# Second attention: two maps per step in row halves of the array, and a shorter chain of small operations in the first projections

**Trace summary.** The page is one execution under the profiler, slowest core; times in us unless marked ns, Lnnn a source line. Parts: engine busy times, 40 slices in busy tenths (PEclk is TensorE's granted clock), DMA queues, the critical chain, the costliest instruction groups (busy, mean ns, idle before and its releaser), DMA issues.

```text
span 929.7 us, 12962 instructions
## 1 busy us (share of the span) xinstructions
PE 773.6 (83%) x4156; PEld 470.1 (51%) x4156; DVE 528.6 (57%) x1372; ACT 415.7 (45%) x851; POOL 391.8 (42%) x430
## 2 busy tenths in 40 slices
PE   6864678868979999983889999988985889999990
PEld 4532233645667887862433333323323568788770
DVE  5895878753224444423578888886845224444431
ACT  3255687233203232344457777774783213323330
POOL 0254000037715767673222222231156544676663
PEclk9996799977989999995989999999998799999995
DMA  8926759923436888754635554321024255897856
GB/s 261 316 96 147 229 107 263 310 66 120 146 125 147 190 192 173 157 91 106 157 71 121 105 95 86 61 47 23 2 80 149 101 163 126 182 210 157 175 104 160
DMA packets 154267, 130.61 MB, mean 140 GB/s; under 512 B 50456, under 2 KB 150360, under 8 KB 153944
## 3 DMA queue, kind: packets, MB, share of 16 engines
q1 hardware_dynamic: 131160, 102.96, 42.9%
q0 software_dynamic: 23040, 26.83, 14.3%
HBM read 78.54 MB, written 55.16 MB: 144 GB/s over the span
## 4 chain that ended last, share of the span: by engine, by line
PE 59%; DVE 10%; issue 8%; POOL 7%; DMA 7%; ACT 5%; SPq 3%; POOLq 0%; ACTq 0%; DVEq 0%
PE PS L811 18%; PE PS L942 6%; POOL xbuf L1947 6%; PE PS L1000 6%; PE PS L926 6%; PE PS L840 6%; PE PS L846 3%; PE PS L801 3%; PE PS L483 2%; PE PS L578 2%; SPq L324 1%; DVE nm L1428 1%; DMA stack_mem<-parts 1%; DMA parts<-W 1%; SPq L313 1%
## 5 line engine op out<-in xcount | busy, mean ns | idle before, releaser
L811 PE MATMUL PS<-stack_mem,W 128*112 128x256 f32 (+1 forms) x768 | 184.5, 384 | 0.0
L1428 DVE TENSOR_REDUCE nm<-PS 128x1 f32<-128x512 f32 x256 | 162.3, 683 | 34.2 <-PE PS L926 33.7
L1847 ACT ACTIVATE e_mem<-PS 128x512 f32<-128x512 f32 x256 | 139.2, 600 | 55.9 <-PE PS L1000 55.2
L811 PEld LDWEIGHTS PS<-stack_mem,W 128*112 128x112 f32 (+1 forms) x768 | 132.5, 182 | 30.6 <-issue 9.9
L1947 POOL DMA_INDIRECT xbuf<-W,idx x96 | 94.2, 982 | 91.1 <-DVE W L1344 62.2
L1372 DVE COPY stack_mem<-PS 128x512 f32<-128x512 f32 x64 | 44.3, 692 | 122.1 <-PE PS L801 122.1
L926 PE MATMUL PS<-stack_mem 96*128 96x512 bf16 x256 | 97.0, 386 | 11.4 <-DVE nm L1428 4.3
L1000 PE MATMUL PS<-stack_mem 99*128 99x512 bf16 x256 | 96.9, 384 | 2.8 <-ACT e_mem L1847 2.2
L1751 ACT ACTIVATE stack_mem<-PS,meta_w 128x256 f32<-128x256 f32 x128 | 50.3, 474 | 95.8 <-PE PS L846 90.7
L1759 ACT ACTIVATE e_mem<-PS 64x256 f32<-64x256 f32 x64 | 24.1, 377 | 124.7 <-PE PS L811 124.7
L1960 POOL DMA_INDIRECT y0a<-stack_mem,meta_i x32 | 49.6, 1551 | 53.6 <-ACT stack_mem L1751 48.4
(11 more groups left out here) (214 smaller groups left out, 1238.9 us busy)
## 6 DMA issues: line engine op xcount, KB each, us to landing
stack_mem<-xbuf SPq DMA_DIRECT2D x64, 289.0 KB, 4.4
xbuf<-empty SPq DMA_DIRECT2D x2, 4624.0 KB, 26.4
parts<-W SPq DMA_DIRECT2D x64, 128.0 KB
stack_mem<-w_dram SPq DMA_DIRECT2D x128, 64.0 KB
stack_mem<-parts SPq DMA_DIRECT2D x32, 192.0 KB
stack_mem<-parts SPq DMA_DIRECT2D x64, 96.0 KB
stack_mem<-w_dram SPq DMA_DIRECT2D x64, 88.0 KB
W<-w_dram SPq DMA_DIRECT2D x1, 3080.0 KB, 15.2
```

What stands on the lines that cost most here:

```text
L811: last = mm(PS[0:width, 2 + 2 * (e % 2) + x, to:to + CAP], weights(e, c, lo, width), XBT[e % 2][:, c, :], start=(c == 0), stop=(c == C - 1))
L1428: v.tensor_reduce(nm[:, w % 2, x // MU, x % MU:x % MU + 1], PS[:, row_bank(z), :], AX_X, ALU.max, negate=True).then_inc(S["u1_maxed"], 1)
L1847: act_fn(E[j % 2][:, m, :], PS[:, y % 3, :], ACT.Exp, scale=SCALE1).then_inc(S["u1_exp"], 1)
```

**Old kernel.**

| what | value |
|---|---|
| time, median of 3 runs | 932.14 us (926.99 to 933.23) |
| the profiled execution: time, span | 931.83 us, 929.7 us |
| busy, share of span | PE 83%, DVE 57%, ACT 45%, POOL 42% |
| 62 to 80 us (first projections): busy of 18.00 us | PE 6.13, DVE 16.32, ACT 10.25, POOL 10.46 |
| 560 to 600 us (loop of the second attention): busy of 40.00 us | PE 39.94, DVE 35.62, ACT 29.92, POOL 10.25; granted clock 1.00 |
| the loop in the chain of waits | first score at 479.44 us, last copy of an output ends at 696.60 us |

**Reference program.**

```python
# first attention, before the scores: rope on q and k, then a layer norm over the 16 elements of each head
m = mean(x); v = var(x); (x - m) * rsqrt(v + eps) * scale + bias
# second attention: 16 heads, two maps of 8 dimensions each
p1 = softmax(einsum('bthd,bshd->bhts', q1, k1) * scaling)
p2 = softmax(einsum('bthd,bshd->bhts', q2, k2) * scaling)
attn = p1 @ v - lambda_full * (p2 @ v)
```

**Change tried.** In the second attention a step handles two maps. The stack of a pair holds one map in partitions 0 to 63 and the other in 64 to 127, so a step is two matmuls of 64 rows, one for each half, into two neighbouring banks. The maximum is no longer in the stack: two more matmuls, with a fixed 0/1 matrix `pick` as weights and the turned maxima `MR` as the moving operand, add it to the scores in PSUM. The DMA that wrote the maxima into the stack is gone. The maximum and the exponential take both banks in one instruction. Scores, row scores and the side work of the other batch share one ring of three bank pairs, in the order of a table made at build time; row scores run 14 pairs ahead. A unit's stack is loaded by 12 DMAs instead of 6, of the same bytes together.

In the first projections ScalarE scales the sums to means and takes sqrt(sum/16 + eps) in one activation; VectorE keeps the sums and the reciprocal. In the first FFN the first normalisation comes before the statistics of the last tiles, and the matmuls that keep the clock up are placed elsewhere.

```diff
+        KH = [... .rearrange("p (m t) -> p m t", m=2) for r in range(4)]   # QH likewise; MR: 2 buffers
-        AHEAD = 28
+        AHEAD = 14
+        PAIRS = 8
+        def ring_table():
+            place, free, last = {}, {}, {}
+            def take_pair(key, r, sem_value):
+                place[key], free[key] = r, last.get(r)
+                last[r] = sem_value
+            for z in range(AHEAD):
+                take_pair(("row", z), 1 + z % 2, ("u1_maxed", z + 1))
+            turns = [0, 1, 2] if AHEAD % 2 == 0 else [0, 2, 1]
+            for y in range(PAIRS * UNITS):
+                uses = [(("score", y), ("u1_exp", y + 1))]
+                if y + AHEAD < PAIRS * UNITS:
+                    uses.append((("row", y + AHEAD), ("u1_maxed", y + AHEAD + 1)))
...
+                for key, sem_value in uses:
+                    take_pair(key, turns[0], sem_value)
+                    turns = turns[1:] if key == "route" else turns[1:] + turns[:1]
...
# TensorE, second attention
+                def ring(key):
+                    if RING_FREE[key]:
+                        pe.wait_ge(S[RING_FREE[key][0]], RING_FREE[key][1])
+                    return 2 * RING[key]
                 def row_scores(z):
...
-                    mm(PS[:, row_bank(z), :], QS[slot][0:96, x % MU, x // MU * P:(x // MU + 1) * P], KS[slot][0:96, x % MU, :],
-                       start=True, stop=True).then_inc(S["u1_max"], 1)
+                    bank = ring(("row", z))
+                    for h in range(2):
+                        last = mm(PS[:, bank + h, :], QH[slot][half(h), x, i * P:(i + 1) * P], KH[slot][half(h), x, :],
+                                  start=True, stop=True)
+                    last.then_inc(S["u1_max"], 1)
+                def scores(u, j, x):
+                    y = PAIRS * u + 2 * j + x
+                    bank = ring(("score", y))
+                    for h in range(2):
+                        mm(PS[:, bank + h, :], KH[u % 4][half(h), x, j * P:(j + 1) * P], QH[u % 4][half(h), x, :],
+                           start=True, stop=False)
+                    for h in range(2):
+                        last = mm(PS[:, bank + h, :], pick[half(h), x, :], MR[u % 2][half(h), :], start=False, stop=True)
+                    last.then_inc(S["u1_scores"], 1)
# TensorE, the unit
-                        for m in range(MU):
-                            y = 16 * u + 4 * j + m
-                            if y >= 3:
-                                pe.wait_ge(S["u1_exp"], y - 2)
-                            mm(PS[:, y % 3, :], KS[u % 4][0:99, m, j * P:(j + 1) * P], QS[u % 4][0:99, m, :],
-                               start=True, stop=True).then_inc(S["u1_scores"], 1)
-                            if y + AHEAD < 16 * UNITS:
+                        for x in range(2):
+                            y = PAIRS * u + 2 * j + x
+                            scores(u, j, x)
+                            if y + AHEAD < PAIRS * UNITS:
                                 row_scores(y + AHEAD)
# VectorE, ScalarE
-                    v.tensor_reduce(nm[:, w % 2, x // MU, x % MU:x % MU + 1], PS[:, row_bank(z), :], AX_X, ALU.max, negate=True)
+                    v.tensor_reduce(nm[:, w % 2, i, x::2], PS[:, bank:bank + 2, :], AX_X, ALU.max, negate=True)
-                            act_fn(E[j % 2][:, m, :], PS[:, y % 3, :], ACT.Exp, scale=SCALE1)
+                            act_fn(E[j % 2][:, x::2, :], PS[:, bank:bank + 2, :], ACT.Exp, scale=SCALE1)
# first projections, VectorE
-                        ch.link(v.tensor_reduce(hs1[:, r, :], Y4[t % 4]..., AX_X, ALU.add))
-                        v.tensor_scalar(hs2[:, r, :], hs1[:, r, :], 1.0 / HD, None, ALU.mult).then_inc(S["a0_mean"], 1)
+                        v.tensor_reduce(hs1[:, r, :], Y4[t % 4]..., AX_X, ALU.add).then_inc(S["a0_total"], 1)
...
-                        ch.link(v.tensor_scalar(hs3[:, r, :], hs3[:, r, :], 1.0 / HD, EPS, ALU.mult, ALU.add))
-                        v.reciprocal(hs3[:, r, :], hs3[:, r, :]).then_inc(S["a0_var"], 1)
+                    ch.link(v.reciprocal(hs4[:, t % 2, :], hs4[:, t % 2, :]))     # now in scale(t), before the product
# first projections, ScalarE
+                        act_fn(hs2[:, t % 2, :], hs1[:, t % 2, :], ACT.Copy, scale=1.0 / HD).then_inc(S["a0_mean"], 1)
-                        act_fn(hs4[:, t % 2, :], hs3[:, t % 2, :], ACT.Sqrt).then_inc(S["a0_rstd"], 1)
+                    act_fn(hs4[:, t % 2, :], hs3[:, t % 2, :], ACT.Sqrt, bias=epsv[:, 0:1], scale=1.0 / HD).then_inc(S["a0_rstd"], 1)
```

More of the change, by code:

```diff
@@ L130, in macaron_kernel @@
         one = sb("one", [P, 1])
-        mp = sb("mp", [P, TB, 3, MU], BF16)
-        mr = sb("mr", [3 * MU, N], BF16)
+        epsv = sb("epsv", [P, 1])
+        mp = sb("mp", [P, TB, 2, P // 2], BF16)
+        pick = sb("pick", [P, 2, P], BF16)
+        pickf = sb("pickf", [P, 2])
         m8 = sb("m8", [P, T])
@@ L150, in macaron_kernel @@
         QS = [stack_mem[:, 2048 * r + 1024:2048 * r + 2048].bitcast(BF16).rearrange("p (m t) -> p m t", m=MU) for r in range(4)]
+        KH = [stack_mem[:, 1024 * r:1024 * r + 512].bitcast(BF16).rearrange("p (m t) -> p m t", m=2) for r in range(4)]
+        QH = [stack_mem[:, 1024 * r + 512:1024 * r + 1024].bitcast(BF16).rearrange("p (m t) -> p m t", m=2) for r in range(4)]
+        MR = [stack_mem[:, 4096 + 256 * r:4352 + 256 * r].bitcast(BF16) for r in range(2)]
         E = [e_mem[:, 2048 * r:2048 * r + 2048].rearrange("p (m t) -> p m t", m=MU) for r in range(2)]
@@ L209, in macaron_kernel @@
         HSQ = [take(WFF, P).rearrange("p (t d) -> p t d", t=TB) for _ in range(2)]
-        AHEAD = 28
+        AHEAD = 14
         UNITS = 16
-        SIDE_ROW = dict(xt0=200, xt1=204, out0=212, out1=216, ln0=236, ln1=240, route=256)
-        def row_bank(z):
-            return 3 + (z + sum(at_row <= z for at_row in SIDE_ROW.values())) % 3
+        PAIRS = 8
+        SIDE_AT = {(10, 2, 1): "xt0", (10, 3, 1): "xt1", (11, 1, 1): "out0", (11, 2, 1): "out1", (12, 3, 1): "ln0",
+                   (13, 0, 1): "ln1", (14, 0, 1): "route"}
+        SIDE_FREE = dict(xt0=("xt_ready0", 13), xt1=("xt_ready0", 14), out0=("res_done0", 3), out1=("res_done0", 4),
+                         ln0=("xt_ready0", 15), ln1=("xt_ready0", 16))
+        def ring_table():
[10 more added lines that the diff above has]
+                    uses.append((("row", y + AHEAD), ("u1_maxed", y + AHEAD + 1)))
+                side = SIDE_AT.get((y // PAIRS, y % PAIRS // 2, y % 2))
+                if side:
+                    uses.append((side, SIDE_FREE.get(side)))
+                for key, sem_value in uses:
+                    take_pair(key, turns[0], sem_value)
+                    turns = turns[1:] if key == "route" else turns[1:] + turns[:1]
+            return place, free
+        RING, RING_FREE = ring_table()
         def side_bank(name):
-            z = SIDE_ROW[name]
-            return 3 + (z + sum(at_row < z for at_row in SIDE_ROW.values())) % 3
+            return 2 * RING[name]
         FLOG = [PS[:, 2 * h + 1, P:2 * P].rearrange("p (t e) -> p t e", t=TB) for h in range(2)]
@@ L422, in clear_slots @@
                     sp.dma_start(slots[:, lo:hi, s, D:], bc(empty[:, s, D:], [P, hi - lo, ROW - D], 1)).then_inc(S["init_rows"], 16)
-            def max_rows(u, slot):
-                sp.wait_ge(S["u1_mr"], u + 1)
-                sp.dma_start(QS[slot][96:99, :, :], mr[:, :]).then_inc(S["u1_mrow"], 16)
             def load_unit(u):
-                load_stack(1, u % 4, u % 8, u // 8)
+                slot, b = u % 4, u // 8
+                for h in range(2):
+                    maps = bass.ds(u % 8 * MU + 2 * h, 2)
+                    for first, count, cq, ck in RUNS:
+                        rows_at = slice(64 * h + 8 * first, 64 * h + 8 * (first + count))
+                        for dst, x, c in ((QH, 0, cq), (KH, 1, ck)):
+                            sp.dma_start(dst[slot][rows_at, :, :], parts[1][x, b, maps, c:c + count, :, :]
+                                         .rearrange("m c i t -> (c i) m t")).then_inc(stk[slot], 16)
             store_half(1, 0, 0)
@@ L652, in attn0 @@
                     t = s - 3
+                    if t == T - 1:
+                        pe.wait_ge(S["a0_rope"], T)
+                        pe.wait_ge(S["a0_v"], T)
+                        keep_busy(8, 4)
                     if t >= 0:
@@ L950, in turn_rows, with post_first @@
                     last.then_inc(S["u1_ot"], 1)
[L952 to L974, removed]
+                def post_first(u, j, x):
+                    at_y = (u, j, x)
+                    if at_y == (10, 2, 1):
+                        transpose_pair(6, 0, 0, S["att_ready0"], 1, ring("xt0"))
+                    elif at_y == (10, 3, 1):
+                        transpose_pair(6, 0, 1, S["att_ready0"], 2, ring("xt1"))
+                    elif at_y == (11, 1, 1):
+                        out_pair(1, 0, 0, ring("out0"))
```

(182 more changed lines are left out.)

74 lines of the change are left out of this document (24 added, 50 removed).

**Estimate beforehand.** It took VectorE (10.7 us a unit) as the new limit, TensorE at 10.5, neither full: 12.5 us a unit. Wins of 16 (loop) + 8 (first projections) + 1 (norms) - 2 (loads) = 23 gave 909 us, range 886 to 925.

**After the run.** Change in run time: +1.2%.

The changed kernel takes 942.45 us (median of 4 runs, 941.74 to 944.16) against 930.46 us in the runs beside it: ratio 1.0124, 95% interval 1.0087 to 1.0161. It is slower by 1.2%.

What follows compares the result with a forecast made beforehand.

Steps and rivals of the forecast that it cites:

- The two halves of a step run side by side: Second attention's loop: a pair's two half matmuls overlap, costing 0.22 us for its rows and 0.44 for its scores.
- the strongest way to a loss: Second attention: halves do not overlap, a unit takes 15.8 us, the loop loses about 35 us: 960 us.
- The engines' work in a unit: Second attention, per unit after the change: TensorE 10.5 us, VectorE 10.7 us, ScalarE about 9 us.
- The 0.53 us put on for 512 more elements of a maximum: VectorE in the second attention: 512 more elements cost about 0.53 us, making a double maximum 1.14 us.
- VectorE is the new limit: Second attention's loop: VectorE comes up as the limit, eight double maxima 9.1 us, 10.7 us a unit in all.
- With the coarser ring, 12.5 us a unit, 16 us won over the loop: Second attention: three pairs serve scores and rows, neither engine is full; estimated 12.5 us a unit, about 16 us won.
- A unit takes 13.6 us before, 12.2 of work and the rest waiting: Old second attention: loop of 217 us, 13.6 us a unit, 12.2 of it TensorE work, the rest waiting.
- First projections 8 us, first norms 1 us, loads -2 us: 7 us: Before the loop: about 1 us won on each of eight tiles, 1 us from norms, 2 us lost to twelve loads.

**Why the prediction was wrong.**

The prediction said 909 us, 23 us won; the kernel took 942.45 us, 12 us more than before. The main cause of the loss is the order of TensorE's work on a ring of three bank pairs: in every two steps TensorE waited for an exponential of 1.03 us on a pair that it had only just filled, and the product with V, 1.0 us, stood behind that wait. Moving that product in between the two steps, with the copy of the output one step earlier, took the kernel from 942.45 to 926.20 us and the loop from 231.4 to 216.0 us, with the same instructions on the same ring. That is about half of the distance to the forecast. Most of the other half is a wrong figure for the loop before, from which 16 us were to be won.

- *The two halves of a step run side by side.* Right. Two 64-row matmuls took 0.22 us, as one full one before. What the prediction named as the strongest way to a loss, halves one after the other, did not happen. The kernel ended on that side in another way.
- *The engines' work in a unit.* About right. VectorE's double maximum was taken as 1.14 us and was 1.18 in a row of two; the exponential took 1.03. TensorE was busy for 33.4 of 40 us in the loop, VectorE for 32.4: in a unit of 13.5 us that is 11.3 and 10.9 us, against 10.5 and 10.7 in the forecast. The 0.53 us put on for 512 more elements of a maximum does not come out of the two times that it was said to come from (0.61 for 512 and 0.42 for 256 would give 0.38); it measured 0.57, so the size was right without its working.
- *VectorE is the new limit.* Wrong. With the maximum over half of the keys the loop took 230.7 us instead of 231.4. With half of the exponentials it took 206.0 (one run of each). ScalarE was the least busy of the three (25.7 of 40 us), and its latency set the pace.
- *With the coarser ring, 12.5 us a unit, 16 us won over the loop.* This is the step that failed, in the wait first. The prediction named the wait for the maximum and the 1 us of the product with V, and took a guess for what they cost together. It did not follow the third wait: row scores take the pair that the scores of the step before have used, so they wait for its exponential. Scores (0.55 us), exponential (1.03), row scores (0.39) and product (0.99) with the gaps are 3.10 us for two steps, four times a unit, and 0.33 and 0.59 us of transposes: 13.3 us, by the trace 13.5. The loop lost 14.2 us where 16 were to be won.
- *A unit takes 13.6 us before, 12.2 of work and the rest waiting.* This failed too, and the 16 us rest on it. 13.6 us is the whole loop of 217.2 us divided by 16. In the first ten units, which hold the second attention alone, a unit took 12.67 us, and TensorE was busy for 39.94 of 40 us there, so little waiting was left to win. The last six, between which the other batch's side work stands, took 98.9 us, 16.5 each. Against 12.67 us, a unit of 12.5 would have won less than 2 us over the ten. The kernel with the product between the two steps shows it: its unit took 12.39 us, what the prediction had hoped for, and its loop 216.0 us, only 1.2 less than before (116.3 us instead of 118.3 for the first ten units, 99.7 instead of 98.9 for the last six).
- *Is it only the queue behind the exponential?* No. With the product ahead of the row scores, the exponential left the cycle and the maximum came in: 3.25 us for two steps, and 947.18 us for the kernel. By the chains, whichever refill of a pair stands behind the product, the engine that empties the pair starts 1 us later, and the next refill of that pair stands ahead of the next product. Between the two steps both engines work on a filled pair while the product runs, and the chain goes over VectorE only once a unit.
- *Why the old loop did not suffer.* This is argued, not shown by a run: it had three single banks for each of the two emptying engines, emptied in 0.52 and 0.61 us, so that each had two more banks filled or being filled. With the same six banks in pairs the two share three, and one pair of slack serves both. The Trainium skill, "TensorEngine Tiling (Array Packing)", section "PSUM Bottleneck", says that tiling makes TensorE faster, but not the emptying of PSUM; the traces agree: row scores fell from 0.22 us a map to 0.22 for two, while the exponential went from 0.52 a map to 1.03 for two and the maximum from 0.61 to 1.18.
- *First projections 8 us, first norms 1 us, loads -2 us: 7 us.* The sum was right: the loop was reached 7.55 us earlier, and 4.4 to 8.8 us earlier in the five other profiled kernels with the new first projections. Its terms were not all right, so part of that is luck. A tile takes 0.72 us less, not 1. The first norms do not show: the first tile starts at 34.46 to 35.36 us in these six kernels, 35.07 before. The last tile starts 3.8 to 4.7 us earlier; the rest is won between there and the loop, and no run separates it or the loads. With the new first projections alone in the old kernel the loop was reached 7.9 us earlier, but the kernel ended only 4.0 us earlier (925.52 against 929.48 us, ratio 0.9949, 0.9920 to 0.9979).
- *Nothing was forecast behind the loop.* It took 4.0 us more, 237.1 us instead of 233.1. In the five other profiled kernels with the new first projections it took 234.2 to 236.2, 235.9 of them with the old second attention, so none of it is shown to come from the second attention. The same matmuls ran slower there, at a lower granted clock: the 16 of the output projection took 5.84 us instead of 4.67, and 5.17 to 5.67 in the five others. Why the clock was lower is left open.

The sum as measured: 7.55 won ahead of the loop, 14.2 lost in it, 4.0 lost behind it, 10.7 us of span.

**What to carry to other kernels.**

When a change makes every engine's work smaller but coarser, the busy times tell only the floor; walk one round of the ring instead: write down which refill waits for which eviction, and what stands between them in the in-order queue of the engine that refills. A long block there (here 1 us in every two steps) belongs where every engine that empties the ring still has something filled; one place in the order was worth 16 us here. An engine that is busy for two thirds of the time can be the one that sets the pace. And take the time before from a stretch that holds only the work that is changed: a loop of 217.2 us divided by its 16 units gave 13.6 us a unit, where the units without side work took 12.67.

**What was not expected of the hardware.**

After a product with V, which uses 128 rows and 32 columns of the array, a matmul of another shape takes 0.32 us of the chain instead of 0.22, in the kernel before (99 rows and 128 columns, 591.04 us, L1000) and after (two of 64 rows and 128 columns, 578.16 us, L957): 0.10 us at each such place, and it belongs in a sum of short matmuls.

Behind the loop the granted clock differed between kernels. PE in 10 us windows around the output projection (busy, instructions, granted clock, DMA share, GB/s), the kernel before and then after:

```profile
706.60:716.60 10.00, 7.56 (x46) 0.97 0.31 111
```

```profile
713.30:723.30 10.00, 8.35 (x31) 0.83 0.31 111
```

In the 16 matmuls of the projection themselves the granted clock was 0.78 before (705.19 to 709.86 us) and 0.63 after (712.26 to 718.10). Each is a mean over a part at 1.2 GHz (0.50) and a part at 2.4 GHz (1.00): before, the clock stood at 0.50 until 707 us, after until 716. In both kernels TensorE had been busy for 3.00 us of the 7 between the end of the loop and the matmuls ahead of the projection, while VectorE finished the norms of the attention (5.23 and 5.39 us busy). The kernel with the old second attention and the new first projections stood at 0.65, so the new second attention is not needed for the lower clock. Each of these figures is of one execution.
